# Three heads' masks on GpSimd, whole K stacks, and a deferred norm in an fp32 transformer kernel

**Profiler page.** How to read it: one execution, slowest core, us unless ns; L and a number is a source line. 1 busy time by engine, 2 the same in 40 slices (tenths; PEclk the granted TensorE clock), 3 DMA queues, 4 the chain that set the end, 5 groups by cost and what they waited for, 6 DMA issues and landing times. The chain is left out here.

```text
span 4964.0 us, 108340 instructions
## 1 busy us (share of the span) xinstructions
PE 4354.7 (88%) x36730; PEld 3415.0 (69%) x36730; DVE 2658.5 (54%) x5139; ACT 2347.7 (47%) x3388; POOL 1757.6 (35%) x1016
## 2 busy tenths in 40 slices
PE   4687978989899898998989989878999997999997
PEld 1355856767677676776767767656777785777776
DVE  5464326757677575676767767553444442334333
ACT  4331117868778686786878878632111111111111
POOL 1041006646465564665646656330000000113112
PEclk9688989999999999999999999989999998999999
DMA  6345569898998989989899899582110123014000
GB/s 228 112 169 214 222 209 354 311 295 327 292 331 312 298 325 275 324 312 301 324 298 329 308 321 323 199 305 83 41 35 25 51 84 116 26 34 173 30 26 26
DMA packets 365283, 1038.80 MB, mean 209 GB/s; under 512 B 47333, under 2 KB 145637, under 8 KB 295527
## 3 DMA queue, kind: packets, MB, share of 16 engines
q1 hardware_dynamic: 327062, 905.28, 53.3%
q0 software_dynamic: 38096, 132.14, 7.6%
HBM read 859.03 MB, written 178.26 MB: 209 GB/s over the span
## 5 line engine op out<-in xcount | busy, mean ns | idle before, releaser
L1123 DVE CUSTOM_DVE_ANT_0 unit<-score,unit 128x1024 f32<-128x1024 f32 x1024 | 1249.3, 1220 | 771.9 <-PE score L998 574.9
L962 POOL TENSOR_TENSOR unit<-unit,mask 128x2048 f32<-128x2048 f32 x256 | 1051.3, 4107 | 944.0 <-DMA unit<-in_bias 942.4
L1009 PE MATMUL turn_ps<-eye,unit 128*128 128x128 f32 x8192 | 1155.0, 279 | 12.0 <-DVE probs_t L1073 10.7
L1073 ACT COPY probs_t<-turn_ps 128x512 f32<-128x512 f32 x1536 | 849.8, 583 | 550.1 <-PE turn_ps L1009 536.2
L1009 PEld LDWEIGHTS turn_ps<-eye,unit 128*128 128x128 f32 x8192 | 968.5, 143 | 195.7 <-issue 55.9
L1083 ACT ACTIVATE unit<-unit,neg_max 128x2048 f32<-128x2048 f32 x512 | 1028.0, 2008 | 64.5 <-DVE neg_max L1131 52.4
L996 PE MATMUL score<-k_stack,q_stack 128*128 128x512 f32 x2048 | 860.2, 490 | 141.7 <-DMA k_stack<-k_dram 132.0
L1025 PE MATMUL out_ps<-probs_t,v_tile 128*32 128x128 f32 x16384 | 502.7, 275 | 123.3 <-DVE ctx_out L1142 62.5
L1025 PEld LDWEIGHTS out_ps<-probs_t,v_tile 128*32 128x32 f32 x16384 | 435.9, 110 | 173.6 <-issue 171.0
L996 PEld LDWEIGHTS score<-k_stack,q_stack 128*128 128x128 f32 x2048 | 363.4, 198 | 149.4 <-issue 148.6
L1571 PE MATMUL ex_acc<-w,ex_hid 128*128 128x512 f32 x1536 | 389.0, 404 | 50.2 <-DVE ex_hid L1670 50.2
(11 more groups left out here) (218 smaller groups left out, 3887.0 us busy)
## 6 DMA issues: line engine op xcount, KB each, us to landing
unit<-in_bias SPq DMA_DIRECT2D x512, 1024.0 KB, 6.5
mask<-mask_dram SPq DMA_DIRECT2D x128, 512.0 KB, 6.1
q_stack<-q_dram SPq DMA_DIRECT2D x512, 64.0 KB, 3.5
k_stack<-k_dram SPq DMA_DIRECT2D x128, 256.0 KB, 11.9
mask_dram<-mask_bf SPq DMA_DIRECT2D x32, 512.0 KB, 3.6
x2t<-x2t_dram SPq DMA_DIRECT2D x16, 1024.0 KB, 7.8
q_dram<-qk_parts SPq DMA_DIRECT2D x32, 512.0 KB, 2.8
k_dram<-qk_parts SPq DMA_DIRECT2D x32, 512.0 KB, 2.7
```

Of the source, the lines that this page charges most:

```text
L962: nc.gpsimd.tensor_tensor(at, at, mask[n][:], ALU.add).then_inc(premasked, 1)
L1009: last = nc.tensor.transpose(turn_ps[bank][:, j * P:(j + 1) * P], unit[n * HG + h][:, keys], keep.eye[:])
L1073: copy(probs_t[n][:, h, r * QK:(r + 1) * QK, :], turn_ps[bank][:].rearrange("p (j q) -> p j q", q=P)).then_inc(turn_free[bank], 1)
L1123: nc.vector.tensor_tensor_reduce(out=unit[u][:, cols], in0=score[c][:], in1=unit[u][:, cols], scale=1.0, scalar=LOWEST, op0=ALU.add, op1=A ...
```

**Starting point.**

- time, median of 3 runs: 4960.77 us (4957.2 to 4969.04)
- profiled execution, its own time: 4965.54 us
- its span in the trace: 4964.0 us
- TensorE matmul (PE) busy: 4354.7 us, 88%
- VectorE (DVE) busy: 2658.5 us, 54%
- ScalarE (ACT) busy: 2347.7 us, 47%
- GpSimd (POOL) busy: 1757.6 us, 35%
- mean granted TensorE clock: 0.949
- moved by DMA: 1038.80 MB, mean 209 GB/s
- best of 40 slices, mean DMA rate: 354 GB/s
- 410 to 3380 us: PE / DVE / ACT / POOL busy: 2617.44 / 1840.54 / 1964.66 / 1468.18 us
- 410 to 3380 us: mean busy share of the DMA engines: 0.86

**Task.**

```python
# B=2, S=2048, D=512, 16 heads of 32, FF=2048, 8 experts; all fp32
x = x + strength * response(x)            # gate and low-rank response
x = rotate(x, theta, phi)
# block with attention
x = _ln(x) * (1.0 + scale) + shift
q, k, v = heads(x @ Wq + bq), heads(x @ Wk + bk), heads(x @ Wv + bv)
scores = jnp.einsum('bhqd,bhkd->bhqk', q / math.sqrt(HEAD_DIM), k)
scores = scores + attention_bias          # (2, 16, 2048, 2048) fp32
scores = jnp.where(src_mask, -jnp.inf, scores)
probs = softmax(scores)
x = x + (merge(probs @ v) @ Wo + bo)
h = _ln(x) * g2 + beta2
x = x + (_gelu2(h @ W1 + b1) @ W2 + b2)   # _gelu2(x) = x * sigmoid(1.702 x)
# one expert of 8 for each of the two sequences
h = gelu(x @ Wi[expert_idx] + bi)
r = h @ Wo[expert_idx] + bo + x
y = (r - mu) * rsqrt(var + 1e-12)
return y * gamma + beta
```

**Patch.**

- Attention: GpSimd masks heads 0, 1 and 3; only head 2 keeps the mask matmul. Its splits cover 5 pieces per group (the feed-forward weights and the output projection's), in tiles 3 to 7.
- K is kept in DRAM as whole stacks of 128 rows per head. The projection stores each head's rows twice (eight DMAs for a part of four heads, where there was one), and attention loads a stack in one DMA of 1 MB instead of four of 256 KB. The loads are issued ahead of the wait for the slot's last transpose.
- VectorE normalises the previous context ahead of the head's bias add, not behind it.
- The experts' weights are split by GpSimd during the feed-forward stage, 8 pieces in each of its 8 groups of 512 tokens. That stage also drops its second hidden buffer.
- Experts' layer: the moments, the square root and the normalisation of a group of tokens are done among the chunks of the next group, and the loads at its start come in another order.

```diff
--- before.py
+++ after.py
@@ -652,6 +652,10 @@
         qk_stored = [k.sem(f"pj_qk_stored{n}") for n in range(2)]
         v_stored = [k.sem(f"pj_v_stored{n}") for n in range(2)]
         NJ = 3 * C
+        k_rows = scr.k.rearrange("(h copy w f) s -> h copy w f s", h=H, copy=2, w=2)
+        K_STORES = 2 * HG
+        PER_PART = C // 2 * (1 + K_STORES)
+        stores_before = lambda j: j // 2 if j < C else C // 2 + (j - C) // 2 * K_STORES
...
@@ -664,8 +668,14 @@
                 g = it * 2 + n
                 for m in range(2 * C):
                     sp.wait_ge(lo_done, g * 2 * C + m + 1)
-                    dst = (scr.q if m < C else scr.k)[:, (m % C) * P:(m % C + 1) * P, ds(g * GTOK, GTOK)]
-                    sp.dma_start(dst.rearrange("w f s -> f w s"), parts[m % 2][:].bitcast(F32)).then_inc(qk_stored[m % 2], 16)
+                    if m < C:
+                        dst = scr.q[:, m * P:(m + 1) * P, ds(g * GTOK, GTOK)]
+                        sp.dma_start(dst.rearrange("w f s -> f w s"), parts[m % 2][:].bitcast(F32)).then_inc(qk_stored[m % 2], 16)
+                    else:
+                        for h in range(HG):
+                            for copy in range(2):
+                                dst = k_rows[(m - C) * HG + h, copy, :, :, ds(g * GTOK, GTOK)]
+                                sp.dma_start(dst.rearrange("w f s -> f w s"), parts[m % 2][h * DH:(h + 1) * DH].bitcast(F32)).then_inc(qk_stored[m % 2], 16)
...
-    BY_POOL = (1, 3)
+    BY_POOL = (0, 1, 3)
+    FIRST_WORK = 3
...
-            for a in range(4):
-                sp.dma_start(kst[h][a * DH:(a + 1) * DH, :].bitcast(F32),
-                             scr.k[a % 2, ds(feat + h * DH, DH), ds(b * S, S)]).then_inc(k_loaded[h], 16)
+            sp.dma_start(kst[h][:].bitcast(F32), scr.k[ds(feat * 4 + h * P, P), ds(b * S, S)]).then_inc(k_loaded[h], 16)
 
         def load_v(sp, g, half):
...
+                        if h < LEAD and t == NQ - 1 and not last:
+                            load_k(sp, g + 1, h + LEAD)
+                        if h >= LEAD and t == NQ - 2 and not last:
+                            load_k(sp, g + 1, h - LEAD)
                         sp.wait_ge(turned, (number(it, n, h) + 1) * QN)
                         sp.sem_inc(sp_idle, 1)
                         if ahead:
                             load_bias(sp, s + 2, n, h)
-                        if h < 2 and t == NQ - 1 and not last:
-                            load_k(sp, g + 1, h + LEAD)
-                        if h >= LEAD and t == NQ - 2 and not last:
-                            load_k(sp, g + 1, h - LEAD)
                         if h == 0 and ahead:
...
                         premask(g, t, BY_POOL[0])
-                        if t < WORK:
-                            split_rows(g, t)
-                            if t + 1 < WORK:
-                                load_rows(g, t + 1)
+                        j = t - FIRST_WORK
+                        if 0 <= j < WORK:
+                            split_rows(g, j)
+                            if j + 1 < WORK:
+                                load_rows(g, j + 1)
                             elif not last:
                                 load_rows(g + 1, 0)
-                        premask(g, t, BY_POOL[1])
+                        for h in BY_POOL[1:]:
+                            premask(g, t, h)
 
...
                             more = not (last and n == 1 and h + LEAD >= HG)
+                            if h == 1 and not first:
+                                normalise(it - 1, n)
                             if more:
                                 add_bias(*ahead, 0)
                             for r in BY_DVE:
                                 take(dve, nc.vector.tensor_copy, it, n, h, r)
-                            if h == 1:
-                                if not first:
-                                    normalise(it - 1, n)
-                                if not (first and n == 0):
-                                    invert(*before(it, n))
+                            if h == 1 and not (first and n == 0):
+                                invert(*before(it, n))
                             if more:
                                 add_bias(*ahead, 1)
...
+        def over_pairs_after_first(eng, body):
+
+            for n in range(2):
+                body(n, n, True, n == 1)
+            with eng.Fori(1, NG // 2 - 1) as it:
+                for n in range(2):
+                    body(it * 2 + n, n, True, True)
...
+                sp.dma_start(res[:], tile_of(source, 0)).then_inc(res_loaded, 16)
+
+                def store(g):
+                    sp.wait_ge(out_ready, g * GT + GT)
+                    sp.dma_start(tile_of(dest, g), o_t[:]).then_inc(out_stored, 16)
+
+                def body(g, n, more, prev):
                     if more:
                         sp.wait_ge(hid_ready, g * FC + 1)
                         load_h(sp, g + 1, 1 - n)
+                    if prev:
+                        store(g - 1)
                     sp.wait_ge(acc_taken, g * GT + 2 * GT)
                     if more:
                         sp.dma_start(res[:], tile_of(source, g + 1)).then_inc(res_loaded, 16)
-                    sp.wait_ge(out_ready, g * GT + GT)
-                    sp.dma_start(tile_of(dest, g), o_t[:]).then_inc(out_stored, 16)
-                over_pairs(sp, body)
+                    if not experts:
+                        store(g)
+                if experts:
+                    over_pairs_after_first(sp, body)
+                    store(NG - 1)
...
+                    pool.dma_start(chosen_t[:], row(i.expert)).then_inc(e_loaded, 16)
+                    pool.wait_ge(e_loaded, 16)
+                    chosen = [pool.value_load(chosen_t[0:1, b:b + 1], min_val=0, max_val=E - 1) for b in range(B)]
+                    rows_in, rows_out = i.Wi.rearrange("e r (n c) -> (e r n) c", c=D), i.We.rearrange("e r c -> (e r) c")
+                    jobs = [(src, dst, b, part) for b in range(B) for src, dst in ((rows_in, scr.wi), (rows_out, scr.we)) for part in range(2)]
+
+                    def eighth(g):
+
+                        for n, (src, dst, b, part) in enumerate(jobs):
+                            at = g * 2 * P + part * P
+                            done = g * len(jobs) + n
+                            pool.dma_start(w32[:], src[ds(chosen[b] * FF + at, P), :]).then_inc(w_loaded, 16)
+                            pool.wait_ge(w_loaded, done * 16 + 16)
+                            pool.sem_inc(idle, 1)
+                            nc.gpsimd.tensor_copy(whr[:], w32[:]).then_inc(w_high, 1)
+                            pool.wait_ge(w_high, done + 1)
+                            nc.gpsimd.tensor_tensor(wlr[:], w32[:], whr[:].bitcast(F32), ALU.subtract).then_inc(w_low, 1)
+                            pool.wait_ge(w_low, done + 1)
+                            pool.sem_inc(idle, 1)
+                            for w, tile in enumerate((whr, wlr)):
+                                pool.dma_start(dst[w][ds(b * FF + at, P), :], tile[:].bitcast(F32)).then_inc(w_stored, 16)
+                            pool.wait_ge(w_stored, done * 32 + 32)
+                            pool.sem_inc(idle, 1)
+
+                    eighth(0)
                     with pool.Fori(1, NG) as g:
+                        eighth(g)
...
-                        act.wait_ge(fp_taken, g * FC + fc + 1)
+                        act.wait_ge(hid_low, g * FC + fc + 1)
+                        act.sem_inc(act_idle, 1)
                         nc.scalar.activation(sig[fc % 2][:], fp[fc % 2][:], ACT.Sigmoid, scale=1.702, bias=gate_b[:, fc:fc + 1]).then_inc(gate_ready, 1)
 
...
@@ -1701,14 +1763,24 @@
                             split(g + 1, 1 - n, 0)
                         if more and fc in TURN_AT:
                             low(g + 1, 1 - n, fc - TURN_AT[0])
-                    epilogue(g)
+                        if prev and fc in NORM_AT:
+                            moments(g - 1, fc)
+                        if prev and fc == APPLY_AT:
+                            normalise(g - 1)
+                    take(g)
                 for t in range(NT):
                     low(0, 0, t)
                 if not experts:
-                    dve.wait_ge(vec_loaded, 16 * N_VEC)
+                    dve.wait_ge(b_loaded, 16 * N_B)
                     nc.vector.tensor_scalar(gate_b[:], b_in[:, 0], 1.702, None, ALU.mult).then_inc(set_up, 1)
                 split(0, 0, 0)
-                over_pairs(dve, body)
+                if experts:
+                    over_pairs_after_first(dve, body)
+                    for t in range(GT):
+                        moments(NG - 1, t)
+                    normalise(NG - 1)
+                else:
+                    over_pairs(dve, lambda g, n, more: body(g, n, more, False))
 
 
 
```

(86 more changed lines are left out.)

27 lines of the change are left out of this document (14 added, 13 removed).

**Effect.** The kernel now needs 6.6% less time.

| | before | after |
|---|---|---|
| time, median | 4964.69 us (4957.2 to 4969.04, 4 runs) | 4639.3 us (4628.45 to 4641.27, 4 runs) |
| span in the trace | 4964.0 us | 4638.3 us |
| DMA moved | 1038.80 MB | 1055.86 MB |

The ratio is 0.9342, 95% interval [0.9322, 0.9361]: 325 us faster, where 240 were forecast.

A forecast was written before the change was run, and what follows sets the result against it. Attention, with TensorE busy all but a few per cent except at head-group changes, where DMA is full, was taken to dominate. Terms 120 + 65 + 40 - 15 + 40 - 10 = 240 us off gave 4,720 us, range 4,630 to 4,840.

The forecast's parts named there:

- the K stacks: Attention, at changes of head group: half of the 132 us that scores wait for K goes, 65 us off.
- the third mask: Attention, head 0: TensorE no longer adds the mask, 0.47 us twice per tile over 128 tiles, 120 us off.
- the experts' splits: Moved out of attention: about 50 MB leave a stage with DMA 0.86 busy, buying room rather than time.
- the one for the normalisation: Attention: normalising the context ahead of the add removes at most 62.5 us of weighting waits; 40 us counted.
- The allowance of 15 us for other engines: Attention: 15 us taken back, for ScalarE busy 15.3 us per tile and GpSimd's third 4.1 us mask.
- The deferred normalisation in the experts' layer: Experts' stage: of 50.2 us that second matmuls wait for hidden values, 40 us come off.
- The cost of storing K twice and of the splits beside the feed stage: Eight small K transfers instead of one, and splits beside the feed stage, cost 10 us together.
- The way to a slower kernel: Attention: head 0's bias-mask-GpSimd chain 1 us late per tile, splits outlasting feed groups: about 4,990 us; slower 0.05.

**Why the forecast had the direction right and the gain too small.**

The forecast was 240 us off the time, within a range of 120 to 330; the kernel became 325 us faster (ratio 0.9342, interval 0.9322 to 0.9361). The main causes are two, of almost equal size: VectorE normalises the previous context ahead of a bias add, and the K stacks come in one DMA per head. With the normalisation put back alone, the time rose to 4750.19 us, some 118 us above the changed kernel when each is taken against the kernel before on its own chip; with K stored once and loaded in four DMAs per head again, to 4735.23 us, some 106. By the intervals the first is good to about 22 us and the second to about 30.

The time lies inside the range by 9 us, and that is partly luck, as errors of nearly 80 us went both ways: three terms were too small, and the one for the third mask too large. The parts that were taken back one at a time (the normalisation, K, the third mask, the experts' splits) add up to 329 us, without what the experts' stage gained, so the terms are not independent or not as sharp as they look. One reading was off and did not reach the sum: the forecast took the attention stage to last until 3,380 us, 20.8 us per tile, but it ends at 3188.4, 19.3 us per tile.

Of the terms that were too small, the one for the normalisation was furthest off. The forecast took at most 62.5 us of TensorE's waits for it and counted on 40. The list of waits had a second line, 60.9 us under ScalarE's copies of the probabilities, which it left out. It was the same wait. The weighting by V waits for the normalised context and for copies of the tile before, and the trace puts the wait down to whichever came last by its reckoning; in a kernel with the old order, the weighting started 0.05 us after the end of the normalisation in 65 tiles and 0.46 us after it in 62. The two lines of the kernel before counted 65 and 55 times, together about once for each of the 128 tiles, and both vanished when the normalisation alone was moved in the kernel before: 106 us faster, ratio 0.9786 (0.9746 to 0.9826). With it put back in the changed kernel both returned, 44.2 us 65 times and 67.7 us 62 times.

For the K stacks the forecast counted on 65 us, half of TensorE's 132 us of waits for them. The mechanism was right and the half too little. TensorE's waits for K fell to 34.1 us, 27.3 of them in the first load of the stage; with four DMAs of 32 partitions per head they were 99.6 us, and the attention stage 103 us longer. The loads had the same bytes, but in the first 30 us of a group change the DMA engines, full in both cases, moved 392 GB/s with the loads of 128 partitions and 271 GB/s with those of 32 (means of seven changes). The Trainium skill, page "SBUF — State Buffer", section "Door 1: The DMA port swizzle", says that a transfer's bandwidth depends on how many of SBUF's 16 DMA ports its partitions reach; by its table a block of 32 partitions reaches 8 and 128 partitions reach all. The two rates agree with it in direction. No run here separates the ports from the number and size of the transfers.

The third mask on GpSimd was forecast at 120 us, less 15 for other engines, and is worth about 43: given back to TensorE, it brought the time to 4668.42 us. The price of the mask matmuls, 0.47 us twice per tile, was read correctly; that all of it would come off the path did not hold. With two masks TensorE was busy in all of a window of 242 us; with three it was busy in 235.54. Transposes then wait for a copy by VectorE, 52.9 us in 133 waits, where they waited 6.8 us with two masks. That copy stands behind the bias add of the next scores. With heads 1, 2 and 3 masked instead of 0, 1 and 3, the wait stayed at 49.7 us and the time at 4639.66 us, so it is not a mask that comes late. The allowance of 15 us for other engines looked at their busy sums over the stage, which say nothing of the order inside the slot. The 46 us of new wait explain a part of the 77 that are missing, and the list makes this wait too small: in a tile of the changed kernel's timeline it is 1.33 us from the start of the slot's last eight transposes to the next scores, where with two masks it was 0.86, so 0.47 us are lost, of which the list has 0.31. An estimate from this tile, 0.47 us in each of 128, is 60 us; the remaining 17 us are not placed.

The experts' splits were forecast to buy room rather than time. They bought about 62 us: with them back in attention the kernel took 4690.7 us, VectorE's adds waited 129.1 us for GpSimd instead of 43.0 (in the window from 1000 to 2800 us), and the wait of transposes rose to 73.8 us. The forecast looked at DMA bytes alone; GpSimd, at three masks of 4.1 us a tile, has its own queue to keep. Whether its time or the DMA traffic matters more was not separated. The move has a price that was not in the sum either: the experts' stage waits 39.7 us for its first tokens, against 20.0 without it, and the feed stage with this change took 15.2 us longer.

The deferred normalisation in the experts' layer was forecast at 40 us and the experts' stage became 48.3 us shorter, with the wait of 50.2 us for hidden values down to 1.4. This part was not undone alone, so the number is the trace's. Of the 50.2 us, 15.0 are one wait at the start of the stage, and from the stage's first matmul to the first one that takes hidden values it was 22.1 us and is 7.9 now; the loads at the start have another order too, so some 14 of the 48.3 us may be theirs. The cost of storing K twice and of the splits beside the feed stage was set at 10 us together. The double stores alone lengthened the projection by 29.5 us: VectorE waits 65.6 us for the stores of K and 62.2 us for those of q, where it waited only for those of q, 23.8 us, before. TensorE was idle 17 of 283 us in this stretch, and 4 of 253 with K stored once. The feed stage with the change to the next became 16.9 us longer.

The way to a slower kernel, a chain of bias load, mask and GpSimd that comes late for head 0, did not come about: with that head's mask on TensorE and three others on GpSimd, the time was the same.

**What to carry to other kernels.**

When an instruction waits for two things, add up all the lines of its waits and their counts before pricing a change to one of them: if the counts together make about one wait per iteration, it may be one wait, and a run with the order changed alone tells. VectorE works through its instructions in the order of the program, as the timelines show, so first ask of each operation who waits for its result, and put short operations that TensorE needs ahead of long ones it does not yet need. Work taken from the busiest engine is gain only until the next chain inside the same slot holds: compare slot by slot, not by busy sums.

**What the runs showed of the hardware that was not expected.**

DMA engines that are full can differ by over 40% in what they move: in the 30 us from the first K load of a group change on, they moved 256 to 289 GB/s with 32-partition loads of 256 KB and 381 to 406 GB/s with 128-partition loads of 1 MB, at a busy share of 1.02 to 1.04 and of 1.00 to 1.03, with the kernel's other transfers beside both. A stack of 1 MB landed 9.2 us (median) after its issue in one piece, and a quarter of a stack, 256 KB, 11.8 us when four were issued together.

GpSimd's masks took 4115 ns each with 384 of them and 4107 ns with 256, and VectorE's bias add 1219 ns against 1220 ns, though GpSimd's busy time rose from 1757.6 to 2288.4 us. In the changed kernel the 551 adds that ran wholly during a mask took 1219 ns on average and the 144 that ran wholly outside one 1204 ns: the masks slowed the adds by little over 1%, if at all.
